# A recommendation tower on one core: the products of tile 0 put ahead of most of the last two tables' picks, and layer 1 split over two PSUM banks and activated by halves

## The diff under test

TensorE's order from table 8 on is another. Of table 8 the part of tile 0 (128 columns) is picked by itself into `pH`; then come two groups of transposes, the products of tile 0, and only then the other 384 columns of table 8 (into `pG`) and table 9 (into `pH`). Further back, the products of tile 1 stand ahead of the dense part of layer 1 and of the last transposes of tile 2, and transposes of tiles 2 and 3 stand between layer 1 and layer 2. Layer 1 of tiles 0 to 2 writes its first half to `pH` and its second to `pG`, and each half is activated by itself; layer 2 writes to the half of `pH` that is free, and starts on the first half of the activation. The order behind the products of tile 3 stays.

```diff
@@ -118,21 +118,24 @@
 
         pZ = ps("pZ", [P, NP, H])
         pT = [ps(f"pT{i}", [P, TC, P]) for i in range(2)]
+
         pH = ps("pH", [P, C1, P])
-
-        pL = [pT[i][:, 0:C1 // 2, :] for i in range(2)]
-        pG = ps("pG", [P, B])
+        pG = ps("pG", [P, C1, P])
+
+        pL = [[b[:, 0:C1 // 2, :] for b in (pT if t == NT - 1 else [pH, pG])] for t in range(NT)]
 
         def upper(words):
 
             return words.bitcast(BF16)[..., 1:2 * D:2]
 
-        def pick(o):
-
-            if o == NH - 1:
-                return pG[:, :]
-            n = B // H
-            return pZ[:, o % 4 * n:(o % 4 + 1) * n, :].rearrange("p a b -> p (a b)")
+        def pick(o, a, b):
+
+
+            if o < NH - 2:
+                n = B // H
+                return pZ[:, o % 4 * n:(o % 4 + 1) * n, :].rearrange("p a b -> p (a b)")[:, a:b]
+            of = pG if o == NH - 2 and a else pH
+            return of[:, a // P:b // P, :].rearrange("p a b -> p (a b)")
...
@@ -176,8 +180,8 @@
         def sums2(t):
 
             if t == NT - 1:
-                return pH[:, 0:N2 // P, :].rearrange("b s n -> b (s n)")
-            return pG[:, 0:N2]
+                return pG[:, 0:C1 // 2, :].rearrange("b s n -> b (s n)")
+            return pH[:, C1 // 2:C1, :].rearrange("b s n -> b (s n)")
...
         def behind(o):
 
-            first = [(0, c) for c in range(len(CHUNKS[0])) if min(c + 1, 4) == o]
-            return first + [(1, c) for c in range(len(CHUNKS[1])) if min(NH - 4 + (c + 1) // 2, NH - 2) == o]
+            return [(0, c) for c in range(len(CHUNKS[0])) if min(c + 1, 4) == o] + [(1, 0)] * (o == NH - 4)
...
             def pick_rows(o, a, b):
 
-                if 4 <= o < NH - 1:
+                if 4 <= o < NH - 2:
 
                     pe.wait_ge(pick_kept, o - 3)
+                elif o == NH - 1:
+
+                    pe.wait_ge(pick_kept, NH - 1)
                 if o:
...
                 for k in range(HR):
                     n = o * HR + k
-                    pe.matmul(pick(o)[:, a:b], low[:, o % 2, k, :], hot[:, n % RING, a:b],
-                              start=False, stop=(k == HR - 1)).then_inc(picked, 1)
+                    last = pe.matmul(pick(o, a, b), low[:, o % 2, k, :], hot[:, n % RING, a:b],
+                                     start=False, stop=(k == HR - 1))
+                    if b == B:
+
+                        last.then_inc(picked, 1)
+                if b < B:
+                    last.then_inc(picked_first, 1)
...
                 else:
                     if t == 1:
-                        pe.wait_ge(pick_kept, NH)
+                        pe.wait_ge(pick_kept, NH + 1)
 
...
             def sums(t, n):
 
-                if t == NT - 1:
-                    return pL[n // 2][:, n % 2, :], n % 2 == 0
-                return pH[:, n, :], n == 0
+                return pL[t][n // (C1 // 2)][:, n % (C1 // 2), :]
 
             def layer1_dense(t):
                 if t == 0:
                     pe.wait_ge(w1_in, 32)
                     pe.wait_ge(dense_in, 16)
+
+                    pe.wait_ge(pick_kept, NH + 2)
                 elif t < NT - 1:
 
-                    pe.wait_ge(act1, t)
+                    pe.wait_ge(act1, 2 * t)
+                    pe.wait_ge(shifted, t)
                 for n in range(C1):
-                    to, first = sums(t, n)
-                    pe.matmul(to, w1d_s[:, n * P:(n + 1) * P], dnT[:, t * P:(t + 1) * P],
-                              start=first, stop=False, skip_group_check=True)
+                    pe.matmul(sums(t, n), w1d_s[:, n * P:(n + 1) * P], dnT[:, t * P:(t + 1) * P],
+                              start=(n % (C1 // 2) == 0), stop=False, skip_group_check=True)
...
                                          start=False, stop=(j == NJ - 1), skip_group_check=True)
-                    if n == C1 - 1 or (t == NT - 1 and n == C1 // 2 - 1):
+                    if n % (C1 // 2) == C1 // 2 - 1:
                         last.then_inc(sum1, 1)
 
             def layer2_bias():
 
-                pe.wait_ge(act1, NT - 1)
+                pe.wait_ge(act1, 2 * (NT - 1))
                 pe.matmul(sums2(NT - 1), ones[:, :], b2_s[0:1, :], start=True, stop=False)
 
             def layer2(t):
                 if t == 0:
                     pe.wait_ge(small_in, 48)
-
-                    pe.wait_ge(pick_kept, NH)
-                elif t < NT - 1:
-
-                    pe.wait_ge(shifted, t)
-                pe.wait_ge(act1, t + 1)
                 for k in range(C1):
-                    if t == NT - 1 and k == C1 // 2:
-
-                        pe.wait_ge(act1, t + 2)
+                    if k % (C1 // 2) == 0:
+
+                        pe.wait_ge(act1, 2 * t + k // (C1 // 2) + 1)
                     last = pe.matmul(sums2(t), h1[:, k, :], w2_s[:, k, :],
                                      start=(k == 0 and t < NT - 1), stop=(k == C1 - 1))
                 last.then_inc(sum2, 1)
@@ -354,27 +359,32 @@
 
             for n in range(WARM):
                 pe.matmul(pT[0][:, 0, :], ident[:, :], ident[:, :], start=True, stop=True)
-            for o in range(NH - 1):
+            for o in range(NH - 2):
                 pick_rows(o, 0, B)
                 for t, c in behind(o):
                     turn(t, c)
+            pick_rows(NH - 2, 0, P)
+            turn(1, 1)
+            turn(1, 2)
             dots(0)
+            pick_rows(NH - 2, P, B)
+            turn(1, 3)
             pick_rows(NH - 1, P, B)
             turn(2, 0)
             turn(2, 1)
+            dots(1)
             layer1_dense(0)
+            layer1(0)
             turn(2, 2)
             turn(2, 3)
-            dots(1)
-            layer1(0)
+            layer2(0)
+            dots(2)
+            layer1_dense(1)
+            layer1(1)
             turn(3, 0)
-            layer2(0)
-            layer1_dense(1)
             turn(3, 1)
-            dots(2)
-            layer1(1)
+            layer2(1)
             turn(3, 2)
-            layer2(1)
             turn(3, 3)
             turn(3, 4)
             layer1_dense(2)
@@ -486,7 +496,7 @@
 
             def keep_pick(o, a, b):
...
-            def relu1(t):
-                act.wait_ge(sum1, t + 1)
+            def relu1(t, i):
+
+                act.wait_ge(sum1, 2 * t + i + 1)
                 if t:
 
                     act.wait_ge(sum2, t)
-                if t < NT - 1:
-                    act.activation(h1[:, :, :], pH[:, :, :], ACT.Relu).then_inc(act1, 1)
-                    return
-                for i in range(2):
-                    act.wait_ge(sum1, t + 1 + i)
-                    act.activation(h1[:, i * C1 // 2:(i + 1) * C1 // 2, :], pL[i], ACT.Relu).then_inc(act1, 1)
+                act.activation(h1[:, i * C1 // 2:(i + 1) * C1 // 2, :], pL[t][i], ACT.Relu).then_inc(act1, 1)
...
-            for o in range(NH - 1):
+            for o in range(NH - 2):
                 act.wait_ge(picked, (o + 1) * HR)
...
                 for t, c in behind(o):
                     keep(t, c)
+            act.wait_ge(picked_first, 1)
+            keep_pick(NH - 2, 0, 1)
+            keep(1, 1)
+            keep(1, 2)
             act.wait_ge(ones_done, 1)
             spread_even(0, range(Q))
+            act.wait_ge(picked, (NH - 1) * HR)
+            keep_pick(NH - 2, 1, NT)
+            keep(1, 3)
             act.wait_ge(picked, NH * HR)
-            keep_pick(NH - 1, 1, NT)
-            for c in range(len(CHUNKS[2])):
-                keep(2, c)
+            keep_pick(NH - 1, 1, 2)
+            keep_pick(NH - 1, 2, NT)
+            keep(2, 0)
+            keep(2, 1)
             spread_even(1, range(Q - 1))
-            relu1(0)
+            relu1(0, 0)
             spread_even(1, range(Q - 1, Q))
-            keep(3, 0)
-            keep(3, 1)
+            relu1(0, 1)
+            keep(2, 2)
+            keep(2, 3)
             spread_even(2, range(Q - 1))
-            relu1(1)
+            relu1(1, 0)
             spread_even(2, range(Q - 1, Q))
-            for c in range(2, len(CHUNKS[3])):
+            relu1(1, 1)
+            for c in range(len(CHUNKS[3])):
                 keep(3, c)
             spread_even(3, range(Q - 1))
-            relu1(2)
+            relu1(2, 0)
             spread_even(3, range(Q - 1, Q))
-            relu1(3)
+            relu1(2, 1)
+            relu1(3, 0)
+            relu1(3, 1)
```

More of the change, by code:

```diff
@@ L158, in build @@
         picked = sem("picked")
+        picked_first = sem("picked_first")
         pick_kept = sem("pick_kept")
@@ L268, in pick_rows @@
                         pe.wait_ge(hot_done, n + 1 - (OWN if o else 0))
-                    pe.matmul(pick(o)[:, a:b], upper(raw[:, o % RAW, k, :]), hot[:, n % RING, a:b],
+                    pe.matmul(pick(o, a, b), upper(raw[:, o % RAW, k, :]), hot[:, n % RING, a:b],
                               start=(k == 0), stop=False)
@@ L273, in pick_rows @@
                     n = o * HR + k
```

(12 more changed lines are left out.)

## What the kernel has to compute

```python
e = jnp.stack([tbl_f[ids[:, f]] for f in range(26)], axis=1)      # 512 x 26 x 128
T = jnp.concatenate([r_dense[:, None, :], e], axis=1)             # 512 x 27 x 128
Z = jnp.einsum('bnd,bmd->bnm', T, T)
z = Z[:, iu0, iu1]                                                # pairs above the diagonal, 351
h = jnp.concatenate([z, r_dense], axis=1)                         # 512 x 479
h = jnp.maximum(h @ W_top1 + b_top1, 0.0)                         # 512 x 512
h = jnp.maximum(h @ W_top2 + b_top2, 0.0)                         # 512 x 256
y = h @ W_top3                                                    # 512 x 1
```

## Baseline

| | us |
|---|---|
| time, median of 3 runs (lowest to highest) | 109.64 (109.62 to 110.65) |
| the profiled execution: its own time, its span | 109.48, 107.7 |
| busy in the span: PE, DVE, POOL, ACT | 101.4, 73.3, 62.4, 44.9 |
| products of tiles 0, 1, 2, 3 start | 57.13, 68.19, 79.21, 90.23 |
| picks of table 9 start, first transpose of tile 2 starts | 61.01, 64.92 |
| fold of tile 1: ScalarE starts, VectorE ends | 72.18, 78.67 |
| fold of tile 3: ScalarE starts, VectorE ends | 94.22, 100.70 |
| layer 1 of tile 3 starts, the output's DMA is issued | 100.76, 105.93 |

### Its profile

One profiled execution on the slowest core, in us unless ns is written; L12 is line 12 of the kernel. 1 busy time (PEld: TensorE's weight loads), 2 busy tenths in 40 slices (PEclk: granted clock), 3 DMA queues, 4 the chain that ended last, 5 costly groups with the idle time before them and its releaser, 6 DMA issues.

```text
span 107.7 us, 2470 instructions
## 1 busy us (share of the span) xinstructions
PE 101.4 (94%) x990; PEld 70.5 (65%) x995; DVE 73.3 (68%) x191; ACT 44.9 (42%) x104; POOL 62.4 (58%) x72
## 2 busy tenths in 40 slices
PE   4999999999999999999997999999899989999991
PEld 4834445454545444546448858899799969998790
DVE  5399999999999999999700089107950696059601
ACT  4450768060606030504223298419721982096020
POOL 2477777777777777777777677777777500000000
PEclk9999999999999999999999999999999999999999
DMA  1879978282828368962211111211212200000000
GB/s 34 263 294 397 379 221 278 75 266 76 270 74 267 98 205 245 382 241 61 65 50 50 55 49 52 70 56 50 55 49 55 56 20 0 6 0 0 6 0 1
DMA packets 6796, 13.12 MB, mean 122 GB/s; under 512 B 1904, under 2 KB 4080, under 8 KB 6784
## 3 DMA queue, kind: packets, MB, share of 16 engines
q1 hardware_dynamic: 4560, 8.56, 23.7%
q0 software_dynamic: 2080, 4.26, 14.0%
q10 hardware_dynamic: 144, 0.13, 0.5%
HBM read 12.95 MB, written 0.00 MB: 120 GB/s over the span
## 4 chain that ended last, share of the span: by engine, by line
POOL 42%; PE 18%; issue 18%; ACT 8%; DMA 6%; DVE 5%; DVEq 0%
POOL rows L234 42%; PE pZ L297 7%; ACT zT L478 6%; PE pG L349 4%; DMA idx<-ids 3%; DVE zT L443 3%; DMA rows<-tbl,idx 3%; PE pT L326 3%; PE pH L316 2%; PE pH L349 2%; PE pT L248 1%; ACT h L506 1%; DVE zT L441 1%; DVE zT L446 1%; ACT vec L478 1%
## 5 line engine op out<-in xcount | busy, mean ns | idle before, releaser
L234 POOL DMA_INDIRECT rows<-tbl,idx x65 | 61.6, 948 | 22.3 <-issue 19.5
L432 DVE TENSOR_SCALAR hot<-ids_all,row_s 128x512 bf16<-128x512 int16 x78 | 25.0, 390 | 1.8 <-DMA ids_all<-ids_small 1.6
L478 ACT ACTIVATE vec<-pZ 128x512 f32<-128x512 f32 (+1 forms) x9 | 11.4, 1272 | 33.0 <-PE pZ L279 33.0
L478 ACT ACTIVATE zT<-pZ 30x96 f32<-30x96 f32 x64 | 15.4, 241 | 15.3 <-PE pZ L297 11.2
L441 DVE COPY_PREDICATED zT<-take_s,pZ 32x96 f32<-32x96 int32 x16 | 4.2, 264 | 24.1 <-ACT zT L478 23.7
L269 PE MATMUL pZ<-hot,raw 128*128 128x512 bf16 x69 | 17.5, 396 | 0.2
L274 PE MATMUL pZ<-hot,rest 128*128 128x512 bf16 x71 | 17.0, 379 | 0.1
L279 PE MATMUL pZ<-hot,low 128*128 128x512 bf16 x71 | 17.0, 379 | 0.1
L297 PE MATMUL pZ<-vec 128*64 128x54 f32 x512 | 15.8, 223 | 0.8 <-ACT vec L478 0.8
L297 PEld LDWEIGHTS pZ<-vec 128*64 128x64 f32 x512 | 15.3, 138 | 1.4 <-issue 1.3
L443 DVE COPY_PREDICATED zT<-take_s,pZ 30x96 f32<-30x96 int32 x48 | 12.5, 260 | 0.9
(11 more groups left out here) (41 smaller groups left out, 55.4 us busy)
## 6 DMA issues: line engine op xcount, KB each, us to landing
raw<-small SPq DMA_DIRECT2D x9, 512.0 KB, 4.5
ids_all<-ids_small SPq DMA_DIRECT2D x9, 128.0 KB, 4.8
rows<-tbl,idx POOLq DMA_INDIRECT x65, 3.1
w1z_s<-w1z SPq DMA_DIRECT2D x1, 768.0 KB, 6.7
w_s<-w SPq DMA_DIRECT2D x1, 512.0 KB, 7.0
raw<-small SPq DMA_DIRECT2D x1, 384.0 KB, 3.8
dnT<-dense SPq DMA_DIRECT2D x1, 256.0 KB, 5.9
w1d_s<-w1d SPq DMA_DIRECT2D x1, 256.0 KB, 5.3
```

The costliest lines, as they stand in the source:

```text
L234: pool.indirect_dma_start(rows[:, t, f, :], None, tables[f], bass.IndirectOffsetOnAxis(ap=idx[:, t, f:f + 1], axis=0)).then_inc(got[t][c], 16)
L432: dve.tensor_scalar(hot[:, n % RING, :], ids_all[:, o, :], row_s[:, k:k + 1], None, ALU.is_equal).then_inc(hot_done, 1)
L478: return act.activation(to, of, ACT.Copy)
```

## Timing with the edit

Run time went down by 1.1%.

The changed kernel takes 108.13 us (median of 4 runs, 107.80 to 108.36), the kernel before 109.63 in the same comparison. The ratio is 0.9886, with a 95% interval of 0.9847 to 0.9924. By the two medians that is 1.5 us faster; the ratio alone, 1.1%, makes it 1.25 us. The profiled execution took 108.36 us with a span of 106.6 (before: 109.48 and 107.7); TensorE's granted clock is 1.00.

What follows compares the result with a forecast made beforehand. TensorE bounds the kernel from 56 us: removing 2.2 us of waits moves tile 3's products from 90.23 to 88.0, narrow matmuls make it 88.2, the last gathered row 88.6; so 1.6 us of 109.64 go: 108.0 us, range 107.4 to 108.9.

Steps and rivals of the forecast that it cites:

- the removed waits: TensorE's idle time before the products of tile 3: 0.77, 1.1 and 0.3 us, all 2.2 us predicted to go.
- Layer 2 on half an activation: Between layers 1 and 2: half an activation suffices to start layer 2, helping remove two activation waits, 1.1 us together.
- The price of the split: Picks of table 8: 24 added narrow matmuls at about 62 ns each, some 0.2 us more in all.
- The rival, narrow matmuls that cost as much as wide ones: Picks of table 8: about 185 ns per narrow matmul, 3.0 us extra, giving 110.4 us; slower had chance 0.05.
- The bound of the last gathered row: Before the products of tile 3: last row lands at 87.5, about 1.0 us of work follows, products start at 88.6.
- The fold between tiles 1 and 2: Fold ends 6.5 us after its products; tile 2's products start some 10.5 us after tile 1's, about 75.5, nothing lost.
- Behind the products of tile 3: Same order, VectorE's fold still last before layer 1; layer 2 waits 0.5 us for tile 2's later half, inside slack.

## Afterwards

### Why the prediction was right, and where steps of it were off

**The main cause.** From 56 us on the kernel before is bound by TensorE's fixed order of work, and it stood still there for 2.15 us ahead of the products of tile 3: 0.77 for a copy of a pick, 0.30 for gathered rows, twice 0.54 for layer 1's activation. The change lays other TensorE work over these waits, and the same work is done with 1.00 us of waits (0.32 for a fold, 0.68 for the last gathered row). From the end of table 7's picks to the products of tile 3 TensorE took 40.52 us before and 39.10 after; behind that point it is 17.47 and 17.58. These 1.4 us agree with the two medians (109.63 and 108.13, 1.5 us). The two profiled executions lie 1.1 us apart, as the changed one had begun that stretch 0.2 us later and took 0.1 more behind it. Of the 1.42 us the waits account for 1.15 as the profile counts them. Each stop costs more than its counted wait: four transposes are followed after 0.44 us where the next work is ready, but are counted as 0.60 us ahead of a wait. Counted from start to start the stops cost about 2.8 us before and 1.5 after, an estimate from the same groups of work without a stop.

**It is the order that pays, and it needs both of its parts.** The early products of tile 0 by themselves gave 0.8 us (108.87, ratio 0.9926). The new order of layers and transposes without them made the kernel slower than before (111.17, ratio 1.011): the products of tile 1, which it moves ahead, then wait 1.91 us for the fold of tile 0 out of the same PSUM bank. With the products of tile 0 started 5 us sooner that fold is over at 62.8 us, before the products of tile 1 come up at 65.3. The prediction added the removed waits up as if each part paid for its own; the total was right because both parts were there, but the dependence between them was not in it.

**Layer 2 on half an activation: not what removes its wait.** The prediction counted it among what removes the waits of 0.54 us. With the changed order, but layer 1 in one bank and activated whole, those waits stayed away and the kernel took 108.03 us, ratio 0.9880 against 0.9886 of the changed kernel. The two groups of transposes put between layer 1 and layer 2 take 0.94 us and cover the whole activation of 0.60. The halves do something else: they let the fold of a tile end sooner. Counted from the end of table 7's picks, the products of tile 2 started after 26.03 us with them and after 26.34 without. In the time this doesn't show, because the wait for the last gathered row takes it up. Among the traces that no such row held back, the products of tile 3 started after 38.63 us with the halves (the last four gathers left out) and after 39.13 without them; these are two single traces. The halves in the old order were not run.

**The price of the split: smaller than said.** The prediction put 0.2 us on the 24 narrow matmuls, with 62 ns each. They ran from 49.92 to 51.26 us, 56 ns each; with the 3.91 us for the other 384 columns that is 5.25 us against 5.18 for the 512 columns before, so 0.07 us. The 62 ns came from dividing the whole length of a group, 1.48 us for eight matmuls; from the start of one group to the next it is 1.31, or 163 ns each. The rival, narrow matmuls that cost as much as wide ones, is ruled out by the same rows: they would have taken as long as the 24 of 384 columns, 3.9 us, not 1.34. The Trainium skill, "TensorE: Matmul & The Clock Gate", section "Back-to-back issue gap", has N/2.4 + 2.5 ns for an isolated matmul of N columns, 56 ns for 128; this trace agrees, with 56 ns for 128 columns, 163 for 384 and 216 for 512. The same section has 81 ns and 131 ns for 128 and 512 columns in a sustained stream with weight loads; here each matmul had its own weight load, and the measurement decides: 56 and 216.

**The bound of the last gathered row: right in kind, and near in number by luck.** The prediction had the last row land at 87.5 us and the products of tile 3 start at 88.6. In the profiled execution the row landed at 87.8, TensorE had waited 0.68 us for it, and the products started at 89.02. Of the 0.4 us between, 0.3 is the row and 0.1 the work behind it, 1.16 us in place of 1.0. Two larger errors cancelled in the landing time. The last gather was issued 0.86 us later than in the kernel before (85.33 against 84.47), 0.65 of which the first gather was already late. And its row took 2.49 us from issue to landing, where the prediction had used 3.06, read from a gather of tile 2. Without the last four gathers the changed kernel took 107.66 us, so the bound costs 0.5 us by the medians (0.8 by the ratios, 0.9886 and 0.9812). The rest of the 0.68 is taken by the next wait, 0.36 for the copy that frees the bank of the last transpose. The removed waits of 2.15 us could therefore not all be had, and 108.0 in place of 107.5 was forecast for that reason.

**The fold between tiles 1 and 2: nearly as said.** The prediction had the products of tile 2 at 75.5 us, just when the fold of tile 1 is done, with no wait. They started at 75.95 with a wait of 0.32: from the products of tile 1 to those of tile 2 it is 10.6 us, and the fold, not TensorE, sets it now.

**Behind the products of tile 3: as said.** Layer 2 of tile 2 waits for the second half of its activation, 0.31 us where 0.5 was forecast, and this stays inside the time of VectorE's fold, which still ends last before layer 1 of tile 3. The part takes 17.47 us before and 17.58 after.

**What stays open.** With the early products of tile 0 alone the trace of one execution shows next to no gain: the 0.77 us turn into a longer wait for the last rows of tile 2 (1.04 us). Yet the median fell by 0.8 us. That execution was among the slowest of its seven, and its gathers stood some 0.4 us later against TensorE's work than in the middle one of eight traces. That this is why the others keep the gain is argued, not shown. With the last rows of tile 2 not gathered either, the ratio was 0.9891 against 0.9926, with intervals that overlap.

### What to carry to other kernels

Where one engine works through a fixed order and stands still for short copies, look for work of its own that is ready anyway, and put it there; here 0.9 us of transposes covered a whole activation, and splitting it changed nothing in the time as long as a gathered row came last. Before moving a consumer ahead, find who still reads the buffer that it overwrites: the new order of layers, with the products of tile 1 moved ahead, cost 1.5 us by itself, and paid only with the products of tile 0 moved ahead as well. Sum the waits to be removed, then work out the independent stream behind them (here the gathers, 1.25 us for each row block); it gives the bound that the sum can't pass. And where such a bound comes last, it hides what other parts of a change are worth: compare them with the bound taken out.

### What the runs showed of the hardware that was not expected

Splitting a pick by columns was all but free (5.25 us against 5.18), though each of its 24 weight loads was done twice. The profile shows 98 ns for each load and a spacing of 56 ns between matmuls of 128 columns, so the loads overlapped with the matmuls even there.

The gathers, which wait for no engine once their indices are loaded, were not at the same place in every execution. Their first issue stood at 4.29 us in the trace before and 4.94 in the one after, behind the load of the indices, and between 4.23 and 4.94 in all eight traces. From issue to landing a gather took 2.4 to 6.6 us within the one trace of the kernel before, with a median of 3.1. A difference of 0.5 us at a wait for such a row, in a single trace, is within what executions of one kernel differ by (109.18 to 110.11 us for the kernel before in one comparison).
